# Attention pairs on one core: the second head's values ahead of the key projection, and its division ahead of the key's low part

## The edit

On TensorE, the second head's values of pair `s - 2` go from behind the third piece of scores to between the turning of `y` and the key projection. On VectorE, the division of that head goes to before the key's low part, and the maxima of the third piece of scores go from before the key's low part to behind it.

```diff
@@ VectorE
                     for use in y_uses(s):
                         low(use)
-                    maxima(s, 2)
+                    if s >= 2:
+                        norm(s - 2, 1)
                     for use in k_uses(s):
                         low(use)
-                    if s >= 2:
-                        norm(s - 2, 1)
+                    maxima(s, 2)
                     high_3(s)
@@ TensorE
                     scores(s, 1)
-                    for use in y_uses(s) + k_uses(s):
+                    for use in y_uses(s):
+                        give(use)
+                    if s >= 2:
+                        values(s - 2, 1)
+                    for use in k_uses(s):
                         give(use)
                     scores(s, 2)
-                    if s >= 2:
-                        values(s - 2, 1)
                     if s >= 3:
                         z_product(s - 3)
```

## The computation

```python
def ref(x, Q, K, V, W, Wg, W1, W2):
    q = einsum('qdh,bcd->bhcq', Q, x) * sq
    k = einsum('qdh,bcd->bhcq', K, x) * sq
    v = einsum('vdh,bcd->bhcv', V, x) * sv
    att = where(causal, einsum('bhcq,bhCq->bhcC', q, k) / d_query, -inf)
    y = einsum('bhcC,bhCv->bhcv', softmax(att), v)
    x = layernorm(x + einsum('dvh,bhcv->bcd', W, y) * z_scale)
    ...
    h = relu(einsum('nd,edf->enf', x, W1))
    out = einsum('ne,end->nd', combine, einsum('enf,efd->end', h, W2))
    return layernorm(x + out)
```

## The kernel as it stood

| | |
|---|---|
| median of 3 runs | 526.7 us (522.78 to 526.81) |
| profiled execution: time, span | 523.53 us, 521.7 us |
| TensorE busy (matmul) | 436.7 us, 84% |
| VectorE, ScalarE, GpSimd busy | 70%, 59%, 63% |
| chain that ended last: TensorE, VectorE | 64%, 15% |
| window 180 to 240 us: TensorE busy | 58.05 of 60 us, granted clock 0.98 |
| window 150 to 180 us: TensorE busy | 22.95 of 30 us, granted clock 0.83 |

### One profiled run, no edit

The page is one execution under the profiler, slowest core; times in us unless marked ns, Lnnn a source line. Parts: engine busy times, 40 slices in busy tenths (PEclk is TensorE's granted clock), DMA queues, the critical chain, the costliest instruction groups (busy, mean ns, idle before and its releaser), DMA issues.

```text
span 521.7 us, 12755 instructions
## 1 busy us (share of the span) xinstructions
PE 436.7 (84%) x4904; PEld 334.9 (64%) x4904; DVE 363.4 (70%) x792; ACT 306.4 (59%) x585; POOL 330.9 (63%) x262
## 2 busy tenths in 40 slices
PE   4868887999986999998699889569787986968883
PEld 3636665777764777776477677447575875756662
DVE  1665665888878788888788678877646485565463
ACT  2574655777763777875477558448553453545541
POOL 2285466587775486876658756565884764757770
PEclk9997888999988899998799889879978998999998
DMA  8055666689796289997656966754983211313200
GB/s 196 6 101 102 103 102 102 94 134 156 129 144 140 46 162 151 150 164 143 102 104 124 162 124 100 162 105 70 215 170 109 66 61 43 102 40 113 71 21 21
DMA packets 178699, 57.51 MB, mean 110 GB/s; under 512 B 167024, under 2 KB 174192, under 8 KB 178448
## 3 DMA queue, kind: packets, MB, share of 16 engines
q1 hardware_dynamic: 178272, 55.65, 57.5%
q10 hardware_dynamic: 368, 1.05, 0.9%
HBM read 13.64 MB, written 1.11 MB: 28 GB/s over the span
## 4 chain that ended last, share of the span: by engine, by line
PE 64%; DVE 15%; issue 8%; POOL 5%; ACT 5%; DMA 2%; POOLq 0%; DVEq 0%; SPq 0%; ACTq 0%
PE ps_s L883 15%; PE ps_m L260 14%; PE ps_s L260 6%; PE ps_z L260 5%; DVE top_raw L660 4%; PE ps_y L908 4%; PE ps_y L911 4%; PE ps_y L909 4%; PE ps_y L910 4%; PE ps_m L919 3%; POOL xc L412 3%; PE ps_s L888 3%; DVE x L704 3%; ACT p L501 2%; DMA k_raw<-in_L_attn_K_dram 2%
## 5 line engine op out<-in xcount | busy, mean ns | idle before, releaser
L394 POOL TENSOR_TENSOR ph<-p,ph 128x896 f16<-128x896 f32 x64 | 119.7, 1892 | 86.9 <-ACT ph L516 84.2
L501 ACT ACTIVATE p<-ps_s,top 128x128 f32<-128x128 f32 (+3 forms) x256 | 117.2, 529 | 31.4 <-DVE top L665 31.3
L660 DVE TENSOR_REDUCE top_raw<-ps_s 128x2 f32<-128x256 f32 (+3 forms) x128 | 102.4, 820 | 37.4 <-PE ps_s L888 37.4
L883 PE MATMUL ps_s<-kt,qt 64*128 64x128 f32 (+3 forms) x768 | 96.2, 360 | 0.6 <-DVE kt L652 0.3
L908 PE MATMUL ps_y<-v,p_t 128*128 128x66 bf16 x640 | 91.4, 203 | 0.4 <-issue 0.3
L909 PE MATMUL ps_y<-v,p_t 128*128 128x64 bf16 x640 | 90.6, 200 | 0.0
L911 PE MATMUL ps_y<-v,p_t 128*128 128x66 bf16 x640 | 90.4, 201 | 0.0
L910 PE MATMUL ps_y<-v,p_t 128*128 128x64 bf16 x640 | 90.4, 200 | 0.0
L883 PEld LDWEIGHTS ps_s<-kt,qt 64*128 64x128 f32 x768 | 61.0, 196 | 25.2 <-issue 19.2
L908 PEld LDWEIGHTS ps_y<-v,p_t 128*128 128x128 f16 x640 | 65.9, 103 | 15.0 <-issue 11.6
L786 DVE SCALAR_TENSOR_TENSOR kt<-ps_s,qt 128x512 fp32r<-128x512 f32 x64 | 43.1, 687 | 43.5 <-ACT qt L587 43.5
(11 more groups left out here) (138 smaller groups left out, 943.8 us busy)
## 6 DMA issues: line engine op xcount, KB each, us to landing
c_row<-c_rows SPq DMA_DIRECT2D x32, 256.0 KB, 3.2
w_raw<-in_L_ffn_W_dram SPq DMA_DIRECT2D x12, 128.0 KB, 2.8
x_nat<-in_L_attn_x_dram SPq DMA_DIRECT2D x4, 256.0 KB, 3.3
p_t<-ph SPq DMA_TRANSPOSE x64, 5.5
out_dram<-v_rest SPq DMA_DIRECT2D x4, 256.0 KB, 3.4
q_raw<-in_L_attn_Q_dram ACTq DMA_DIRECT2D x1, 512.0 KB, 6.0
k_raw<-in_L_attn_K_dram SPq DMA_DIRECT2D x1, 512.0 KB, 8.6
wo_raw<-in_L_attn_W_dram ACTq DMA_DIRECT2D x1, 512.0 KB, 12.1
```

Of the source, the lines that this page charges most:

```text
L394: pool.tensor_tensor(ph[:, n % 2, h, 1, cols], p[:, n % 2, h, cols], ph[:, n % 2, h, 0, cols], ALU.subtract).then_inc(lo_23, 1)
L501: nc.scalar.activation(p[:, n % 2, h, Q_AT[q]:Q_AT[q] + w], ps_s[:, (3 * n + k) % 2, h, S_AT[q]:S_AT[q] + w], ACT.Exp, bias=top[:, n % 2, ...
L660: nc.vector.tensor_reduce(top_raw[:, n % 2, q, :, 0], ps_s[:, (3 * n + k) % 2, :, S_AT[q]:S_AT[q] + w], AX.X, ALU.max, negate=True).then_i ...
L883: nc.tensor.matmul(banks[h][:, S_AT[q]:S_AT[q] + w], qt[rows[h], n % 2, a, q * P:w], kt[rows[h], n % 2, c, 0:w], start=i == 0, stop=False)
```

## Forecast, written ahead of the run

The prediction took TensorE to set the 9.18 us steady step and a new VectorE-ScalarE round of 9.80 us to replace it. About 0.6 us in some 25 steps gives 15 us, so about 542 us, range 531 to 554.

## On the chip

Slower: a run takes 6.2% more time than it did.

The changed kernel took 558.13 us (median of 4 runs, 553.26 to 560.05) beside 524.74 us for the kernel before on the same chip. The ratio is 1.0623, with a 95% interval from 1.0533 to 1.0713: slower by 6%, over twice what was forecast and outside the stated range. The profiled execution took 557.6 us, with a span of 555.6 us beside 521.7 us. A run more than 1.5% above the fastest of its kernel counts as slow and is left out of the ratios, while the medians are of all runs.

The account below looks back on a forecast made before the run.

Parts of the forecast that it names:

- What bounds the plain steps: In the steady steps TensorE sets the pace at 9.18 us per step; VectorE's own round has about 0.85 us to spare.
- a longer round: Between VectorE and ScalarE, third-piece maxima now wait behind the key's low part: 9.80 us against 9.18, about 0.6 us more per step.
- unable to shorten the round: TensorE can hardly help: the second head's values wait for the first division in mid-step, with the key projection behind them.
- 25 times 0.6 is 15 us: Some 25 of the 32 steps run at the new round's pace, each about 0.6 us longer, 15 us in all.
- layer-norm steps cost a little more: In the few steps where a layer norm makes VectorE the limit, the lost 0.85 us costs a little more.
- steps at a low clock absorb some: Steps at a low clock take up some of the added time; no size given.
- The strongest counter-case: Queued instructions overlap enough to close the new round within 9.18 us; time stays about 526 us; within 1% had chance 0.15.

## Afterwards

### Why the prediction had the direction right and the size wrong

What bounds the plain steps (those without first loads, layer norm or router work) was right: before the change TensorE was busy for all of 55.02 us in six of them, and VectorE had 0.85 us to spare in 9.17. That the change builds a longer round was right as well. The forecast added it up from the third-piece maximum over the exponentials, the key's high part (written by ScalarE) and its low part (subtracted by VectorE) to the next maximum: 9.80 us. With the key's low part put ahead of the maxima and nothing else changed, that round closes in 9.58 us, and the kernel takes 548.59 us, ratio 1.041. With the whole change the step is 9.86 us. That this lies so near 9.80 is in part luck, as there the round closes over TensorE: from the first division over the second head's values and the key projection to the key's high part.

The main cause of the measured slowdown is that the change takes all slack out of the plain steps, in two ways of which each is enough there, and lengthens the layer-norm steps too. One way is the round just told. The other is TensorE's own reordering: the second head's values had filled the time in which VectorE works off the third piece of scores. With TensorE's new order kept and only the maxima put back ahead of the key's low part, the plain step is again 9.86 us and the kernel takes 554.71 us, ratio 1.056. There TensorE idles 0.52 us in each step, since the next step's first scores wait for the key's low part. The forecast named TensorE only as unable to shorten the round; that its move costs as much without the other was missed. In the changed kernel it shows as a wait of 0.45 us of the second head's values for the first division, and the key's high part then waits 0.16 us for the key projection. The Trainium skill, page "Perfetto Trace Analysis", section "Optimization Strategy", advises finding the gaps on the engine in question and the instruction that ends each wait. The trace agrees that this leads to a link of the round: the wait of some 0.45 us recurs step after step, 17 times in all, and VectorE's division ends it.

The step that failed is the multiplication, "25 times 0.6 is 15 us", with the clause that layer-norm steps cost a little more and steps at a low clock absorb some. Only 15 steps are plain; they cost 10.60 us, 0.71 each. The other steps cost more, not less: 11 with layer norms, router or end cost 11.61 us together, and steps 1 to 5 cost 9.39 us. In the first figure waits are the larger part, as far as they could be told from the clock. With TensorE kept busy in its long waits, by products that nobody reads, the two layer-norm steps 12 and 13 run at full clock with and without the change, and they are still 2.02 us longer, of 2.95 us without the products. VectorE's copy of the high part of the probabilities in step 13 shows where, first with the change and then without:

```profile
168.47 0.69 DVE L674 CAST ph<-p 128x1024 f16<-128x1024 f32 x1 [1.33 <-ACT p L501]
```

```profile
160.33 0.69 DVE L674 CAST ph<-p 128x1024 f16<-128x1024 f32 x1 [0.19 <-ACT p L501]
```

Without the change VectorE does the key's low part and the second division while the third piece's exponentials are made. With it both stand ahead of the maximum, and VectorE waits 1.33 us for the exponentials instead of 0.19. All its waits in this step add up to 3.29 us with the change and 2.34 us without: 0.95 us more, in a step that is 0.94 us longer. Why such a step pays a little more than a plain one was not measured apart.

In steps 12 and 13 the clock did not absorb, it added. In the changed kernel TensorE stops there at 177.4 us, waits 5.44 us for VectorE, and the granted clock goes from 1.00 to 0.50, which is 1.2 GHz, until about 189 us. Before, the wait was 5.13 us and the clock was back at about 172.6 us, some 4 us after TensorE resumed; now it takes about 6. The two waits, before and after:

```profile
168.46 1.65 PE L260 MATMUL ps_m<-xt,wq 128*128 128x512 f32 x3 [5.13 <-DVE v_rest L641]
```

```profile
182.88 1.65 PE L260 MATMUL ps_m<-xt,wq 128*128 128x512 f32 x3 [5.44 <-DVE v_rest L641]
```

Windows of the kernel before, with the granted clock third from the end:

```profile
170.00:172.00 2.00, 2.00 (x39) 2.00 (x39) 0.69 (x1) 1.84 (x5) 0.32 (x1) 0.50 1.13 215
172.00:174.00 2.00, 2.00 (x22) 1.61 (x20) 1.27 (x3) 0.93 (x2) 0.98 (x1) 0.86 0.02 3
```

Windows of the changed kernel:

```profile
176.00:178.00 2.00, 1.44 (x23) 1.06 (x21) 1.80 (x3) 1.87 (x4) 0.96 (x1) 1.00 0.02 4
...
180.00:182.00 2.00, 0.00 (x0) 0.00 (x0) 2.00 (x4) 0.00 (x0) 0.75 (x1) 0.50 1.03 198
...
186.00:188.00 2.00, 2.00 (x24) 1.56 (x21) 0.61 (x2) 1.25 (x3) 0.56 (x1) 0.50 0.40 83
188.00:190.00 2.00, 2.00 (x41) 1.80 (x38) 1.24 (x3) 0.76 (x2) 1.09 (x1) 0.75 0.00 0
```

The Trainium skill, page "TensorE: Matmul & The Clock Gate", section "HAM oscillation — how this bites in real kernels", describes a kernel whose waits let the clock drop again and again, so that the work after each wait starts at half rate. The trace agrees: 0.50 behind the wait of 5.44 us.

How much of the 33.4 us (by the medians) is clock was not resolved: the distance of the two kernels with TensorE kept busy is 27.2 us, some 6 us less, with intervals of the ratios over 1% wide on either side. How the 9.39 us of steps 1 to 5 divide between clock and waits stays open. The granted clock there is 0.78 beside 0.87 before. The profiles of the two kernels kept busy are within 0.20 us of each other there, but step 1, which the products do not touch, took 10.12 us in one execution of the kernel before and 12.69 us in another, so one profile cannot tell.

The strongest counter-case, that queued instructions overlap enough to close the round within the old step, was wrong: the overlap is real, but it is worth only about 0.2 us (9.58 us measured for the round alone, 9.80 summed).

### What to carry to other kernels

In a pipeline of engines that each work a list in order, an instruction's place also decides which latency it covers, so before moving work away from a spot on the busiest engine, look at what waits there would be laid open. Follow the round from an instruction to the same one a step later over every engine, on each new order of the lists, and compare each round with the step. Then count the steps by kind: here those with layer norm, router or end paid about 1 us each and the plain ones 0.7, and the plain ones were less than half of all.

### What the runs showed of the hardware

Products that nobody reads, put where TensorE otherwise waits up to some 5 us for VectorE, made the kernel before faster, from 528.49 to 513.66 us, ratio 0.974 (0.961 to 0.988). Its steps 12 and 13, which hold waits of 1.93 and 5.13 us, went from 29.67 us at a mean granted clock of 0.83 to 26.90 us at 1.00. So waits of this length cost time on this chip after they are over, here 2.77 us in two steps, and that was not expected when the prediction was made.
